# Last attention in three token pieces, a transfer for each, and a new order of the steps

**Trace summary.** One profiled execution on the slowest core, in us unless ns is written; L12 is line 12 of the kernel. 1 busy time (PEld: TensorE's weight loads), 2 busy tenths in 40 slices (PEclk: granted clock), 3 DMA queues, 4 the chain that ended last, 5 costly groups with the idle time before them and its releaser, 6 DMA issues.

```text
span 360.1 us, 4578 instructions
## 1 busy us (share of the span) xinstructions
PE 332.9 (92%) x1752; PEld 148.8 (41%) x1752; DVE 244.2 (68%) x325; ACT 192.3 (53%) x236; POOL 70.9 (20%) x45
## 2 busy tenths in 40 slices
PE   8888878989999996889999999989999999999994
PEld 5443232323424442334443444554443334555442
DVE  2799888777688757598876544985993054498514
ACT  3544479776866268735647528047136912704430
POOL 5000000000005750000000165404010002610970
PEclk9875799999999999999999999999999999999998
DMA  7100000000000000000000000000000000001001
GB/s 289 44 0 2 0 1 2 1 2 0 2 0 0 2 0 0 3 1 4 0 4 0 2 0 0 2 0 1 2 3 2 2 0 2 0 0 59 3 0 58
DMA packets 1437, 4.44 MB, mean 12 GB/s; under 512 B 168, under 2 KB 520, under 8 KB 1288
## 3 DMA queue, kind: packets, MB, share of 16 engines
q1 hardware_dynamic: 1416, 4.15, 3.1%
HBM read 2.99 MB, written 1.05 MB: 11 GB/s over the span
## 4 chain that ended last, share of the span: by engine, by line
PE 71%; DVE 16%; ACT 8%; issue 4%; ACTq 0%; DVEq 0%
PE attn_acc L1011 15%; PE attn_acc L1005 10%; PE products L968 7%; PE products L972 6%; DVE neg_max L699 6%; ACT probs L567 5%; PE products L957 4%; PE products L918 4%; PE products L884 3%; PE products L888 3%; DVE neg_max L696 3%; PE products L896 2%; PE products L1060 2%; DVE neg_max L702 2%; PE products L931 2%
## 5 line engine op out<-in xcount | busy, mean ns | idle before, releaser
L567 ACT ACTIVATE probs<-products 128x1024 f32<-128x1024 f32 x120 | 118.1, 1026 | 59.6 <-PE products L980 25.6
L699 DVE TENSOR_REDUCE neg_max<-products 128x2 f32<-128x1024 f32 x64 | 75.7, 1220 | 17.1 <-PE products L918 17.0
L421 POOL TENSOR_TENSOR prob_sum<-prob_sum,probs 128x1024 f32<-128x1024 f32 x24 | 56.6, 2358 | 64.5 <-ACT probs L567 62.3
L1011 PE MATMUL attn_acc<-probs,v 128*128 128x512 f32 x128 | 63.5, 609 | 0.0
L421 POOL TENSOR_TENSOR prob_sum<-probs 128x1024 f32<-128x1024 f32 x4 | 9.5, 2366 | 213.5 <-ACT probs L567 197.8
L1005 PE MATMUL attn_acc<-probs,v 128*32 128x512 f32 x384 | 50.7, 614 | 0.0
L702 DVE TENSOR_REDUCE neg_max<-products 128x1 f32<-128x1024 f32 x32 | 37.6, 1220 | 8.9 <-PE products L923 6.7
L696 DVE TENSOR_REDUCE neg_max<-products 128x4 f32<-128x1024 f32 x32 | 37.3, 1218 | 3.4 <-PE products L931 3.2
L1011 PEld LDWEIGHTS attn_acc<-probs,v 128*128 128x128 f32 x128 | 22.5, 189 | 21.3 <-issue 18.3
L972 PE MATMUL products<-rows_a,rows_b 128*128 128x512 f32 x64 | 29.7, 600 | 0.5 <-DVE neg_max L696 0.5
L723 DVE RECIPROCAL recips<-products 128x128 f32<-128x128 f32 x10 | 9.6, 957 | 24.9 <-PE products L1031 24.8
(11 more groups left out here) (144 smaller groups left out, 396.7 us busy)
## 6 DMA issues: line engine op xcount, KB each, us to landing
w<-w_rest SPq DMA_DIRECT2D x1, 1236.5 KB, 8.0
x<-x SPq DMA_DIRECT2D x2, 512.0 KB, 4.8
tmp<-row_selector SPq DMA_DIRECT2D x1, 512.0 KB, 8.8
y<-x SPq DMA_DIRECT2D x1, 512.0 KB, 2.6
y<-x SPq DMA_DIRECT2D x2, 256.0 KB, 2.0
w<-w_first SPq DMA_DIRECT2D x1, 147.0 KB, 2.2
rounded_a<-max_rows SPq DMA_DIRECT2D x8, 4.0 KB
max_half_rows<-max_rows SPq DMA_DIRECT2D x4, 4.0 KB
```

Of the source, the lines that this page charges most:

```text
L421: engine.tensor_tensor(DS[:, :], first_in, P[:, n % NP, :], ALU.add).then_inc(den_acc, 1)
L567: nc.scalar.activation(P[:, n % NP, :], slot(s), ACT.Exp, scale=SCALE[L]).then_inc(read_act, 1)
L699: nc.vector.tensor_reduce(out=m[:, 2 * t:2 * t + 2], in_=slot(s).rearrange("p (a n) -> p a n", a=2), op=ALU.max, axis=AX.X, negate=True).t ...
L1011: mm = nc.tensor.matmul(acc[:, h], V13[b][:, t0, :], P[:, b_no[q] % NP, h], start=t0 == first, stop=t0 == last)
```

**Old kernel.**

| What | Value |
|---|---|
| median of 3 runs | 362.13 us |
| profiled execution, its own time | 361.89 us |
| span in its profile (1.79 us lie around it) | 360.1 us |
| TensorE (PE) busy | 332.9 us, 92% |
| VectorE (DVE) busy | 244.2 us, 68% |
| ScalarE (ACT) busy | 192.3 us, 53% |
| GpSimd (POOL) busy | 70.9 us, 20% |
| mean granted TensorE clock | 0.968 |

**Computes.**

```python
xn = ((xg - mean) * rsqrt(var + EPS)).reshape(b, c, h, w) * gn_w + gn_b
q, k, v = split(einsum('bchw,oc->bohw', xn, qkv_w) + qkv_b, 3)
attn = softmax(einsum('bic,bjc->bij', q, k) * c ** -0.5)
out = einsum('bij,bjc->bic', attn, v)
x = einsum('bchw,oc->bohw', out, out_w) + out_b + x
```

**Modification.** The last attention's output columns come in three pieces: 0 to 511, 512 to 767, 768 to 1023 (`PIECES`). The first piece is treated as before. The sums of the second and third are not copied by ScalarE: VectorE multiplies them out of `acc` by the spread reciprocals, of which ScalarE copies columns 512 to 1023 to SBUF (`MB`) when `bcast` is done. The third piece's sums go to columns 0 to 255 of `acc`, once the first piece has been copied. Each piece leaves by a transfer of its own (256, 128 and 128 KB). The step `out` of the last unit is gone; seven more P steps stand in `ORDER`, whose letters are mixed anew throughout. `POOL_SUM` stays 8.

```diff
+PIECES = (slice(0, 512), slice(512, 768), slice(768, 1024))
...
 ORDER = (
-    "NNVAAANAANAVAAAATAAABABABABAAAPBAPTBBAABAPBBAABAPA"
-    "BABAPPTVBAAPBABBABPBABABPTPABPBBAPABAPBABPPABBPABP"
+    "NNVAAANAANAVAAVATAAABAABABABAAAPABAPTBABAPBABABAPT"
+    "ABPAPBABABPBAAPBABAPBAPBABPTBABPBABPABAPBABABAPPTB"
...
-                ("PV1", L, b, g, t, 1) for t in range(8)]
+                ("PV1", L, b, g, t, i) for i in (1, 2) for t in range(8)]
...
-        steps["P"] += [("out", L, b, g)]
+        if (L, b) != LAST:
+            steps["P"] += [("out", L, b, g)]
...
-                    for i, h in enumerate(halves):
+                    for i, h in enumerate(PIECES):
                         sp.wait_ge(x_upd, x_no[(3, b)] + i)
                         sp.dma_start(out[b][:, h], X[b][:, h]).then_inc(out_done, 16)
...
-                elif kind == "out" and (L, b) == LAST:
-                    u = s[1:]
-                    act.wait_ge(pv_done, pv_done_at[("B", *u, 7)])
-                    nc.scalar.activation(O[o_tile[u]][:, halves[1]], acc[:, halves[1]], ACT.Identity).then_inc(acc_out, 1)
+                elif kind == "bcast" and (L, b) == LAST:
+                    wait_tile(act, s)
+                    wait_read(act, ("B", L, b, s[3], 7))
+                    nc.scalar.activation(MB[:, halves[1]], slot(s)[:, halves[1]], ACT.Identity).then_inc(recips_out, 1)
...
-                        for i, h in enumerate(halves):
+                        for i, h in enumerate(PIECES):
                             if i == 0:
                                 dve.wait_ge(half_out, 1)
+                                link(nc.vector.tensor_tensor(T[:, h], o[:, h], slot(s)[:, h], ALU.mult))
                             else:
-                                dve.wait_ge(acc_out, out_no[("out", L, b, g)] + 1)
-                            link(nc.vector.tensor_tensor(T[:, h], o[:, h], slot(s)[:, h], ALU.mult))
+                                dve.wait_ge(pv_done, piece_pv[i])
+                                dve.wait_ge(recips_out, 1)
+                                sums = acc[:, h] if i == 1 else acc[:, 0:h.stop - h.start]
+                                link(nc.vector.tensor_tensor(T[:, h], sums, MB[:, h], ALU.mult))
...
-                        q, h = ("B", L, b, g, t0), halves[s[5]]
+                        q, h = ("B", L, b, g, t0), (PIECES if (L, b) == LAST else halves)[s[5]]
                         wait_probs(pe, q)
-                        mm = nc.tensor.matmul(acc[:, h], V13[b][:, t0, :], P[:, b_no[q] % NP, h],
+                        if s[5] == 2 and t0 == 0:
+                            pe.wait_ge(half_out, 1)
+                        to = acc[:, 0:h.stop - h.start] if s[5] == 2 else acc[:, h]
+                        mm = nc.tensor.matmul(to, V13[b][:, t0, :], P[:, b_no[q] % NP, h],
                                               start=t0 == first, stop=t0 == last)
```

More of the change, by code:

```diff
@@ L318, in attention_layers @@
         half_out = sem("half_out")
+        recips_out = sem("recips_out")
         recip_done = sem("recip_done")
@@ L359, in acc_free @@
         def acc_free(L, b, g):
-            i = plan.index(("out", L, b, g))
+            i = plan.index(("oh" if (L, b) == LAST else "out", L, b, g))
             uses = [p for p in plan[:i] if p[0] == "out" and (L or p[1] or p[3] % 2 == g % 2)]
```

30 lines of the change are left out of this document (15 added, 15 removed).

**Estimate beforehand.** TensorE was taken to bound the kernel, busy 332.9 of 360.1 us, so only its waits matter. Opening -2.0, norm -0.9 and end -0.4 sum to -3.3 us, from the profiled 361.89 to 358.6 us; range 355.0 to 362.8.

**Effect.** Run time went down by 0.5%.

The changed kernel took **360.6 us** (median of 12 runs, 359.13 to 364.71) against 362.14 us for the kernel before, measured beside it. The ratio is 0.995, 95% interval 0.9933 to 0.9968: faster by half a per cent, within the 2% that count as no change here. The forecast was 358.6 us, its range 355.0 to 362.8. The profiled execution took 360.72 us with a span of 358.9, against 361.89 and 360.1.

The account below looks back on a forecast made before the run.

Parts of the forecast that it names:

- opening: Layer 0: alternating the two tile kinds lets reductions and exponentials run beside each other; net -2.0 us, fold included.
- norm: Layer 2, image 0: a third group of value products ahead of the normed x fills TensorE's waits; -0.9 us.
- the end: Last attention: two new TensorE waits, then shorter work behind its last product; -0.4 us net.
- The likeliest case: The forecast itself, 358.6 us, with its own range of 356.5 to 360.8 us; chance 0.60.
- half: Opening: half of TensorE's 5.4 us idle time in two stretches from 40 to 82 us goes, 2.6 us.
- the fold's +0.6: Opening: `fold`'s five small VectorE instructions move before 40 us, where VectorE is nearly full; about +0.6 us.
- moved ahead of the wait, it fills that much: Norm: one 0.93 us group of value products fills that much of TensorE's 1.59 us of waits.
- the wait at the exponential: End: image 0's VectorE work delays the eighth addition of maxima and its exponential; TensorE waits 0.5 us.
- TensorE's sum is unchanged and its last B tile still ends at 342.81: End: spreading image 0's reciprocals only moves from the start to between the last B tiles; no change.
- Waits that move: Rival: each freed wait comes back at the next place, only fractions stay; 361 to 363 us, chance 0.21.
- The alternation: Rival: the opening's alternation works fully, -7.7 us in all with norm and end, 354.2 us; chance 0.14.
- The clock: Rival: full clock returns later than 40 us in the opening, slower; 367.4 us if at 62, chance 0.05.

Follow-up runs that it names:

- the late fold: Changed kernel with only the fold's five VectorE operations put back where the kernel before had them; 360.62 us, ratio 0.996.
- the later spreading: Changed kernel, end in the old order, last denominators' product three value products later, reciprocals' spreading four behind it instead of three; 357.67 us, ratio 0.9898.

**Why the prediction held, and where its sizes were off.**

The sum was -2.0 - 0.9 - 0.4 = -3.3 us; the two traces give -1.6 - 0.16 - 0.59 for opening, norm and the rest, +1.20 - 0.31 for the end, and +0.26 ahead of the first `top`: -1.2. The likeliest case was right in sign and class, and 360.6 us lies just inside its own range of 356.5 to 360.8; it was 2 us too good. That it stayed inside is in part luck: the end missed by 1.3 us, and 0.59 from the middle, forecast at 0, covered some of it. That 0.59 is no accident of one execution: every profile with the new middle takes 154.5 to 154.8 us from the query projection of layer 2 to the norm of layer 3, image 1, and every one with the old 155.1 to 155.3. Which step of it gives the gain, no run shows. The 0.26 ahead of the first `top` is chance: with the same order up to there and without the short opening the mark lies at 25.42 to 26.11 us.

**Opening: right.** The mechanism is the one named: alternation took 1.74 us from TensorE's idle time (5.39 to 3.65, forecast near 3), and VectorE's idle time before its reductions from 40 to 82 fell with it, 7.2 us beside 9.3 (forecast near 6). Its group there answers to the earlier trace rows:

```profile
L702 DVE TENSOR_REDUCE neg_max<-products 128x2 f32<-128x1024 f32 x29 | 34.4, 1219 | 7.2 <-PE products L924 6.7 <-DVE max_folds L713 0.3
```

Its inner terms were off in opposite ways: "half" was 1.4 us rather than 2.6, and the fold's +0.6 was nothing (64.25 us between the marks before, 62.88 with the late fold, 62.65 with both). Between 25 and 40 VectorE is nearly full, but TensorE there had tiles to go on with at half clock.

**Norm: mis-sized, -0.9 against -0.16.** The step that failed is "moved ahead of the wait, it fills that much". These are TensorE's rows at the norm now, beside the earlier trace rows:

```profile
141.23 0.36 PE L1078 MATMUL products<-mean_var,w 128*128 128x4 f32 x2 [1.39 <-DVE mean_var L807]
141.52 2.78 PE L1011 MATMUL attn_acc<-probs,v 128*32 128x512 f32 x24
144.23 0.73 PE L963 MATMUL products<-rounded_a,rounded_b 64*128 64x512 f32 x4
145.95 1.10 PE L890 MATMUL products<-x_norm,w 128*128 128x512 f32 x2 [0.99 <-ACT x_norm L616]
```

The third group did fill the small wait. But from the norm's product to the query projection it takes 4.72 us, before 4.76: VectorE's chain of small operations for scale and shift sets that, whatever TensorE does meanwhile, for ScalarE's normed x waits for it. First VectorE's last addition of layer 1 for image 0, before; then the same and ScalarE's step, now:

```profile
138.65 1.28 DVE L766 SCALAR_TENSOR_TENSOR x<-tmp,gamma_bv,x 128x1024 f32<-128x1024 f32 x1
```

```profile
137.66 1.28 DVE L772 SCALAR_TENSOR_TENSOR x<-tmp,gamma_bv,x 128x1024 f32<-128x1024 f32 x1
...
144.99 0.81 ACT L616 ACTIVATE x_norm<-x,norm_scale_shift 128x512 f32<-128x512 f32 x1 [2.17 <-DVE norm_scale_shift L824]
```

The wait before the query projection, forecast at 0.5 or gone, is 0.99. What the new order did give lies ahead of the product: the statistics on VectorE release it now, where it was a tile before, and it follows the addition by 3.57 us (137.66 to 141.23) in place of 4.04 (138.65 to 142.69). Of this 0.47, 0.35 had been lost ahead of the addition (49.18 against 48.83), and 1.39 us of waiting stayed. Work moved into a wait shortens nothing if another chain sets the wait's end.

**End: wrong in sign, -0.4 against +0.9 (1.20 less the transfer's 0.31).** The pieces' own terms were right: 256-column products 0.43 us apart, 0.42 and 0.48 us behind the last one, 0.31 from the transfer. So was the wait at the exponential in its place and cause. VectorE's last addition, forecast at 357.3 or 54.65 us behind the norm, ended 56.22 behind it, 1.57 later. Two steps failed on that path. The first is "TensorE's sum is unchanged and its last B tile still ends at 342.81". The spreading left the start, but in the new order a value product of image 0 stands behind `top` and no longer ahead of it, so TensorE reaches `top` sooner and waits there for VectorE's last reduction. Before, and now:

```profile
322.97 0.27 PE L949 MATMUL products<-w,neg_max 128*8 128x128 f32 x1
...
342.65 7.89 PE L1011 MATMUL attn_acc<-probs,v 128*128 128x512 f32 x18
```

```profile
320.78 0.27 PE L955 MATMUL products<-w,neg_max 128*8 128x128 f32 x1 [0.56 <-DVE neg_max L705]
...
341.19 3.60 PE L1020 MATMUL attn_acc<-probs,v 128*128 128x512 f32 x8
```

The start got no shorter, and the spreading among the B tiles came on top: from the norm to the first value product behind the last B tile it takes 40.63 us (300.56 to 341.19) and not 40.00 (302.65 to 342.65). The prediction had this 0.63 at nothing. The second is the size of the wait: 1.07 and not 0.5 (the wait ahead of the last spreading 0.28 and not 0.45), since image 0's multiply and addition were priced at 2.53 us by rows in which GpSimd was idle, and took 3.52 beside its sums. These two give 1.20 of the 1.57, small terms the rest. A third failure lies under them. The prediction had GpSimd's last sum end just when the product for the denominators came up (349.2 against 349.4), and took that as no wait. It is the floor: seven sums of 2.36 us in a row. Where the exponential isn't waited for and the product keeps its place, TensorE waits 1.0 to 1.1 us for GpSimd at that product, in three orders out of three with these sums. Of the two waits only the one that ends last shows; both had to go, and three value products moved ahead did it. With the later spreading too, the distance is 53.95 us, 1.07 below before; with the transfer's 0.31 that is the -1.4 that the prediction gave for an end without waits.

The Trainium skill, GPSIMD Engine Reference, section Key points, says that GpSimd shares its SBUF interfaces with VectorE and that they contend when VectorE's instruction has two SBUF inputs. The trace agrees: the addition, both of whose tensor inputs lie in SBUF, took 1.28 us alone, 2.31 and 3.08 beside sums, and the multiply and the additions of maxima, with one input in PSUM, took 1.21 to 1.23 at all times.

The estimate of 3.4 us that the prediction worked out from the Trainium skill, TensorE: Matmul & The Clock Gate, section Back-to-back issue gap, for sixteen products of 256 columns in place of eight of 512, does not hold for these fp32 products: nine of them take 4.10 us in the run with the order of before at its end (from 351.28 on), where nine of 512 took 7.72, and the time with the pieces alone was not above before.

**Rivals.** Waits that move (361 to 363 us) is what happened at the end, inside the forecast's own range. The alternation did not work fully: 1.7 of 5.4 us of idle time went. The clock did not come back late: it rose between 40 and 41 us, before between 39 and 40, after equally long stretches at half speed. That it "fell while VectorE held TensorE back" is not what the rows of before show: TensorE was busy in all of 18 to 22 us, the clock fell in 22 to 23 (0.84), and the next waits for VectorE came behind it.

**What to carry to other kernels.**

A cheaper step is an earlier step for whatever stands behind it in the queue: when products are cut in half, recount in microseconds, not in steps, where each later step meets its partner engine. Before moving VectorE work, look what GpSimd does at the new place; an operation with both inputs in SBUF is priced by rows in which GpSimd is busy, or as slow. And when a wait is freed without effect, look for a second engine that ends within half a microsecond of it.

**What the runs showed of the hardware.**

- A 128x1024 fp32 addition on VectorE from SBUF took 1.28 us alone, 1.34 beside sums of 32 columns, 2.31 and 3.08 beside sums of 1024. In both of these it ended 1.07 us behind the running sum, and the sum that followed took 3.15 and 3.14 us where it takes 2.36.
- One fp32 value product (two matmuls) took 0.86 us at 512 columns, 0.43 at 256, 0.27 at 128.
- With the same order around the norm of layer 2 the granted clock stayed at 2.4 GHz in one profile and stood at 1.2 for about 3 us in three others. TensorE had been busy 0.94 of 2 us just before in all three; in the one without a fall it was once busy only 0.78 of 2 us (142 to 144).
- In the two of these kernels with the order of before throughout, the fall made layer 1 and the norm longer by 0.05 and 0.09 us only (57.68 and 57.72 against 57.63).
